# First block of a recommender kernel: 20 of its 39 embedding rows fetched by one-hot matrix products

## The edit

The host sorts the fields so that the twenty small tables come first, and permutes ids and weights with them. In block 0 the rows of those twenty fields are no longer fetched by POOL. Each small table is padded to 1280 rows and loaded whole as 10 cuts of 128 rows (`small`, 1.64 MB for all twenty). An id is taken apart into its place in a cut (low 7 bits) and its cut (the rest). PE spreads the places over the partitions (20 bf16 products), DVE compares them with the partition number into one-hot matrices, PE multiplies these by the table cuts (20 fp32 products of 160 columns), and DVE masks the 10 candidate rows by the id's cut and adds them up into `rows_kept`. POOL fetches fields 20 to 38 alone in block 0; from block 1 on all 39 fields are fetched as before. The roundings into `sel`, `w0h`, `w1h` and `w1x` and the copy of the folded squares go from DVE to ACT. Further loads are added to SP's queue, ahead of the weights.

```diff
@@ -94,7 +94,15 @@
 FIRST_FIELDS = 20
+CUTS = 10
+HOT_AT = (0, 1, 2, 3, 5)
+HOTS = FIRST_FIELDS // len(HOT_AT)
+FOUND_AT = (6, 7, 0, 1, 2, 3, 5)
+FOUNDS = -(-FIRST_FIELDS // len(FOUND_AT))
 LAY_OUT_AT = (27, 34)
 GATHER_AT = (30, 54)
 GATHER_END = 30
@@ -199,7 +207,7 @@
     return fold
-def build(nc, ids, tables, sel_in, fold_in, w0a_in, w0b_in, w1_in, dense_in, top1_in, b1_in, top2_in, b2_in,
+def build(nc, ids, tables, places_in, small_in, counts_in, sel_in, fold_in, w0a_in, w0b_in, w1_in, dense_in, top1_in, b1_in, top2_in, b2_in,
           top3_in, eye_in, out):
     events = plan()
     n_ev = len(events)
@@ -296,11 +304,22 @@
         b1 = sb("b1", [P, TOP1 // P])
         b2 = sb("b2", [P, TOP2 // P])
         y_row = sb("y_row", [1, P + BATCH])
+        counts = sb("counts", [P, 1 + CUTS])
+        places = sb("places", [FIRST_FIELDS, P], I32)
+        place_i = sb("place_i", [FIRST_FIELDS, P], I32)
+        place_b = sb("place_b", [FIRST_FIELDS, P], BF16)
+        eye_b = sb("eye_b", [FIRST_FIELDS, FIRST_FIELDS], BF16)
+        cut_i = sb("cut_i", [P, FIRST_FIELDS], I32)
+        cut = sb("cut", [P, FIRST_FIELDS])
+        cut_hot = sb("cut_hot", [P, FIRST_FIELDS, CUTS])
         x_dram = nc.dram_tensor("x_dram", (RING, 2, CH1, COLS), F32, kind="Internal").ap()
         stage_sel = maps[:].rearrange("p a d b -> p (a d b)")[0:KR, 0:CH0 * P]
         stage_w0a = products[:, 1, 0:CH0 * MAPS]
         stage_w0b = products[:, 0, 0:CH0 * MAPS]
+        small = products[:, 2:6, :].rearrange("p n c -> p (n c)")[:, 0:FIRST_FIELDS * CUTS * DIM]
+        hot = products[:, 6:9, :].rearrange("p n c -> p (n c)")[:, 0:FIRST_FIELDS * P]
+        masked = products[:, 9, :].rearrange("p (a c) -> p a c", a=2)[:, :, 0:FOUNDS * CUTS * DIM]
         stage_own = stage_w0a[0:FIELDS, OWN * MAPS:(OWN + 1) * MAPS]
         psum = ctx.enter_context(nc.psum_tensor("psum", [P, 8, BANK], F32))
@@ -310,6 +329,17 @@
...
@@ -453,11 +483,14 @@
                     load_dense(events[e - 1][1] + 1, i)
             sp.dma_start(ids_now[:], ids[0]).then_inc(ids_loaded, 16)
+            sp.dma_start(places[:], places_in).then_inc(places_loaded, 16)
+            sp.dma_start(counts[:], counts_in).then_inc(places_loaded, 16)
+            sp.dma_start(eye[:], eye_in).then_inc(places_loaded, 16)
+            sp.dma_start(small, small_in).then_inc(small_loaded, 16)
             sp.dma_start(stage_w0a, w0a_in).then_inc(w0_loaded, 16)
             sp.dma_start(stage_w0b, w0b_in).then_inc(w0_loaded, 16)
             sp.dma_start(fold[:], fold_in).then_inc(w0_loaded, 16)
             sp.dma_start(stage_sel, sel_in).then_inc(sel_loaded, 16)
-            sp.dma_start(eye[:], eye_in).then_inc(sel_loaded, 16)
             sp.dma_start(w1[:].rearrange("p c m -> p (c m)"), w1_in).then_inc(w1_loaded, 16)
             sp.dma_start(ids_all[:], ids.rearrange("b p f -> p b f")).then_inc(all_loaded, 16)
             sp.dma_start(top1[:], top1_in).then_inc(top_loaded, 16)
@@ -527,7 +560,7 @@
                     gather(f)
             pool.wait_ge(ids_loaded, 16)
-            for f in range(FIELDS):
+            for f in range(FIRST_FIELDS, FIELDS):
                 gather(f)
             pool.wait_ge(laid_out[0], 1)
             pool.wait_ge(laid_out[1], 1)
@@ -540,7 +573,11 @@
             def lay_out(b, part, i):
                 lo, hi = FIELD_PARTS[part]
-                dve.wait_ge(gathered[part], 16 * (hi - lo) * (b + 1) + i * (16 * (hi - lo)))
+                here = b == 0 and part == 0
+                if here:
+                    dve.wait_ge(kept, len(FOUND_AT))
+                else:
+                    dve.wait_ge(gathered[part], 16 * (hi - lo) * (b + part) + i * (16 * (hi - lo)))
                 if b > 0:
                     dve.wait_ge(filled, through("fills", first["T", QUARTERS * b - 1], i))
                 if b + 1 < BLOCKS:
@@ -548,6 +585,10 @@
                     flat = ids_all[:].rearrange("p b f -> p (b f)")
                     dve.tensor_copy(ids_now[:, lo:hi], flat[:, at:at + hi - lo] if isinstance(i, int) else
                                     flat[:, bass.ds(at, hi - lo)])
+                if here:
+                    dve.tensor_copy(rows_kept[:, :, FIELDS:FPAD],
+                                    rows_kept[:, :, HALF:HALF + 1]).then_inc(laid_out[part], 1)
+                    return
                 if lo <= HALF < hi:
                     dve.tensor_copy(rows_kept[:, :, FIELDS:FPAD], rows_df[:, :, HALF:HALF + 1])
                 dve.tensor_copy(rows_kept[:, :, lo:hi], rows_df[:, :, lo:hi]).then_inc(laid_out[part], 1)
@@ -643,36 +684,65 @@
                 if (q, at) == CUR_LAST and b > 0:
                     sum_last(1, feat_c, 0, b - 1, i, cur_ready, cur_part, cur_feats)
+            def place_hot(n):
+                dve.wait_ge(placed, n + 1)
+                dve.tensor_scalar(hot[:, n * HOTS * P:(n + 1) * HOTS * P], psum[:, HOT_AT[n], :], counts[:, 0:1],
+                                  None, ALU.is_equal).then_inc(hot_ready, 1)
+            def keep(g):
+                lo, hi = g * FOUNDS, min(FIRST_FIELDS, (g + 1) * FOUNDS)
+                n = hi - lo
+                dve.wait_ge(found, g + 1)
+                dve.tensor_tensor(masked[:, g % 2, 0:n * CUTS * DIM].rearrange("p (f d) -> p f d", d=DIM),
+                                  psum[:, FOUND_AT[g], 0:n * CUTS * DIM].rearrange("p (f d) -> p f d", d=DIM),
+                                  cut_hot[:, lo:hi, :].rearrange("p f c -> p (f c)").unsqueeze(2)
+                                  .to_broadcast([P, n * CUTS, DIM]), ALU.mult).then_inc(masked_ready, 1)
+                dve.wait_ge(masked_ready, g + 1)
+                dve.tensor_reduce(rows_kept[:, :, lo:hi].rearrange("p d f -> p f d"),
+                                  masked[:, g % 2, 0:n * CUTS * DIM].rearrange("p (f c d) -> p f d c", f=n, d=DIM),
+                                  AX.X, ALU.add).then_inc(kept, 1)
+            dve.memset(feat_d[0:NEXT, :], 0.0).then_inc(setup_v, 1)
+            dve.wait_ge(places_loaded, 48)
+            dve.tensor_copy(eye_b[:], eye[0:FIRST_FIELDS, 0:FIRST_FIELDS])
+            dve.tensor_scalar(place_i[:], places[:], P - 1, None, ALU.bitwise_and).then_inc(place_ready, 1)
+            dve.wait_ge(place_ready, 1)
+            dve.tensor_copy(place_b[:], place_i[:]).then_inc(place_ready, 1)
+            dve.wait_ge(ids_loaded, 16)
+            dve.tensor_scalar(cut_i[:], ids_now[:, 0:FIRST_FIELDS], 7, None,
+                              ALU.logical_shift_right).then_inc(cut_ready, 1)
+            dve.wait_ge(cut_ready, 1)
+            dve.tensor_copy(cut[:], cut_i[:]).then_inc(cut_ready, 1)
+            dve.wait_ge(cut_ready, 2)
+            dve.tensor_tensor(cut_hot[:], cut[:].unsqueeze(2).to_broadcast([P, FIRST_FIELDS, CUTS]),
+                              counts[:, 1:].unsqueeze(1).to_broadcast([P, FIRST_FIELDS, CUTS]),
+                              ALU.is_equal).then_inc(cut_ready, 1)
+            for n in range(len(HOT_AT)):
+                place_hot(n)
             dve.memset(act2[:], 0.0).then_inc(top2_act, 1)
             dve.memset(xsel[:].bitcast(F32), 0.0)
             dve.memset(w1x[NEXT:P, 1, :].bitcast(F32), 0.0)
-            dve.memset(feat_d[0:NEXT, :], 0.0).then_inc(setup_v, 1)
-            w0h_flat = w0h[:].rearrange("p c m -> p (c m)")
-            w0l_flat = w0l[:].rearrange("p c m -> p (c m)")
-            rest_l = slice(REST_AT[1], REST_AT[1] + REST)
-
             dve.wait_ge(w0_loaded, 48)
             dve.tensor_tensor(stage_w0a, stage_w0a, stage_w0b, ALU.add).then_inc(setup_v, 1)
             dve.wait_ge(setup_v, 2)
             dve.tensor_scalar(stage_w0a, stage_w0a, 0.5, None, ALU.mult).then_inc(setup_v, 1)
-
-            dve.wait_ge(sel_loaded, 32)
-            dve.tensor_copy(sel[:].rearrange("p s m -> p (s m)"), stage_sel).then_inc(sel_ready, 1)
-            dve.wait_ge(folded, 1)
-            dve.tensor_copy(stage_own, acc[0][0:FIELDS, 0:MAPS]).then_inc(setup_v, 1)
-            dve.wait_ge(setup_v, 4)
-            dve.tensor_copy(w0h_flat, stage_w0a).then_inc(setup_v, 1)
+            dve.wait_ge(cut_ready, 3)
+            for g in range(len(FOUND_AT)):
+                keep(g)
+            w0h_flat = w0h[:].rearrange("p c m -> p (c m)")
+            w0l_flat = w0l[:].rearrange("p c m -> p (c m)")
+            rest_l = slice(REST_AT[1], REST_AT[1] + REST)
             dve.wait_ge(w1_loaded, 16)
             dve.tensor_copy(w1x[0:NEXT, 1, :], w1[0:NEXT, HALF, :])
-            dve.tensor_copy(w1x[:, 0, :], w1[:, HALF, :]).then_inc(setup_v, 1)
-            for n, c in enumerate(split_chunks):
-                dve.tensor_copy(w1h[:, n], w1[:, c:c + PAIR, :]).then_inc(setup_v, 1)
-            dve.wait_ge(setup_v, 6 + len(split_chunks))
+            dve.wait_ge(w_high, len(split_chunks) + 2)
             for n, c in enumerate(split_chunks):
                 dve.tensor_tensor(w1l[:, n], w1[:, c:c + PAIR, :], w1h[:, n].bitcast(F32), ALU.subtract)
```

(58 more changed lines are left out.)

## What the kernel has to compute

```python
e = jnp.stack([tbl_f[ids[:, f]] for f in range(39)], axis=1)          # (1024, 39, 16), written out in the original
z0 = jnp.einsum('bid,bjd->bdij', e, e).reshape(B, D, 39 * 39)
cur0 = jax.nn.relu(jnp.einsum('bdk,kl->bld', z0, W0))                 # 128 maps
next_h, direct0 = jnp.split(cur0, 2, axis=1)
z1 = jnp.einsum('bid,bjd->bdij', e, next_h).reshape(B, D, 39 * 64)
cur1 = jax.nn.relu(jnp.einsum('bdk,kl->bld', z1, W1))
z = jnp.sum(jnp.concatenate([direct0, cur1], axis=1), axis=-1)
h = jnp.concatenate([z, dense_ctx], axis=1)
h = jnp.maximum(h @ W_top1 + b_top1, 0.0)
h = jnp.maximum(h @ W_top2 + b_top2, 0.0)
y = h @ W_top3
```

## Where the time went without the edit

| | before |
|---|---|
| time, median of 3 (lowest to highest) | 814.29 us (812.99 to 820.65) |
| profiled execution, its own time | 814.05 us |
| its span in the trace | 812.0 us |
| mean granted clock of PE | 0.966 of full |
| busy share PE, DVE, POOL, ACT | 92%, 82%, 70%, 59% |
| row fetches on POOL (L478) | 312, 317.3 us busy, 1017 ns each |
| chain that ended last, by engine | PE 90%, POOL 5%, issue 2% |
| DMA moved | 177.43 MB, 219 GB/s mean |

### One profiled run, no edit

One profiled execution on the slowest core, in us unless ns is written; L12 is line 12 of the kernel. 1 busy time (PEld: TensorE's weight loads), 2 busy tenths in 40 slices (PEclk: granted clock), 3 DMA queues, 4 the chain that ended last, 5 costly groups with the idle time before them and its releaser, 6 DMA issues.

```text
span 812.0 us, 10199 instructions
## 1 busy us (share of the span) xinstructions
PE 747.9 (92%) x2790; PEld 488.9 (60%) x2790; DVE 669.0 (82%) x622; ACT 479.9 (59%) x661; POOL 570.3 (70%) x436
## 2 busy tenths in 40 slices
PE   1018999999999999999999999999999999999997
PEld 1005556666666667666666667666666667666664
DVE  4006789997989889997989889997989889998984
ACT  0016456776667666766666667766666666666651
POOL 6767717888878887888878887888878874334341
PEclk8557999999999999999999999999999999999999
DMA  6008989899898999899899979999798989999690
GB/s 204 7 15 230 237 210 261 239 244 237 215 265 221 232 213 268 229 248 243 197 251 249 245 184 255 245 237 254 212 268 207 238 213 257 232 246 258 189 266 16
DMA packets 70927, 177.43 MB, mean 219 GB/s; under 512 B 22542, under 2 KB 27918, under 8 KB 70775
## 3 DMA queue, kind: packets, MB, share of 16 engines
q1 hardware_dynamic: 60919, 174.57, 83.1%
q0 software_dynamic: 9984, 2.58, 3.3%
HBM read 174.43 MB, written 2.63 MB: 218 GB/s over the span
## 4 chain that ended last, share of the span: by engine, by line
PE 90%; POOL 5%; issue 2%; DVE 1%; ACT 1%; DMA 0%; ACTq 0%
PE psum L855 38%; PE psum L897 14%; PE psum L865 11%; PE psum L904 7%; PE psum L837 6%; PE psum L872 6%; POOL rows L478 5%; PE psum L811 2%; PE psum L830 2%; PE psum L819 2%; PE psum L881 1%; PE psum L888 1%; PE psum L889 1%; PE psum L783 1%; DVE products L568 0%
## 5 line engine op out<-in xcount | busy, mean ns | idle before, releaser
L568 DVE TENSOR_TENSOR products<-products,psum 128x1024 f32<-128x1024 f32 x320 | 380.2, 1215 | 19.8 <-ACT psum L720 15.3
L478 POOL DMA_INDIRECT rows<-tbl_dram,ids_now x312 | 317.3, 1017 | 86.3 <-issue 72.5
L855 PE MATMUL psum<-products,w 128*128 128x512 f32 x728 | 343.7, 594 | 2.4 <-DVE products L568 2.4
L487 POOL TENSOR_TENSOR zl<-products,zh 128x1024 fp32r<-128x1024 f32 x90 | 214.2, 2380 | 120.9 <-ACT zh L707 120.5
L855 PEld LDWEIGHTS psum<-products,w 128*128 128x128 f32 x728 | 137.6, 189 | 111.4 <-issue 94.0
L701 ACT ACTIVATE zh<-psum 128x1024 fp32r<-128x1024 f32 (+1 forms) x128 | 117.3, 917 | 107.1 <-PE psum L837 107.1
L707 ACT CAST zh<-products 128x1024 fp32r<-128x1024 f32 x122 | 124.6, 1045 | 69.6 <-DVE products L568 69.6
L576 DVE TENSOR_TENSOR zl<-psum,zh 128x1024 fp32r<-128x1024 f32 x96 | 117.1, 1220 | 16.8 <-ACT psum L702 16.7
L702 ACT ACTIVATE psum<-psum 128x1024 f32<-128x1024 f32 (+1 forms) x128 | 116.2, 908 | 0.8
L897 PE MATMUL psum<-zh,w1h 128*128 128x512 f32 x244 | 108.2, 443 | 0.0
L837 PE MATMUL psum<-xsel,sel 104*128 104x512 f32 (+1 forms) x224 | 99.8, 517 | 3.8 <-DVE xsel L558 1.9
(11 more groups left out here) (62 smaller groups left out, 615.6 us busy)
## 6 DMA issues: line engine op xcount, KB each, us to landing
products<-x_dram SPq DMA_DIRECT2D x320, 256.0 KB, 5.5
products<-x_dram SPq DMA_DIRECT2D x640, 128.0 KB, 5.7
rows<-tbl_dram,ids_now POOLq DMA_INDIRECT x312
x_dram<-xrows SPq DMA_DIRECT2D x32, 80.0 KB
w<-w_dram SPq DMA_DIRECT2D x1, 1280.0 KB, 9.3
top<-top_dram SPq DMA_DIRECT2D x2, 512.0 KB, 10.5
products<-w0a_dram SPq DMA_DIRECT2D x1, 448.0 KB, 3.5
products<-w0b_dram SPq DMA_DIRECT2D x1, 448.0 KB, 4.0
```

Of the source, the lines that this page charges most:

```text
L478: pool.indirect_dma_start(rows[:, f * DIM:(f + 1) * DIM], None, tables[f], bass.IndirectOffsetOnAxis(ap=ids_now[:, f:f + 1], axis=0)).then ...
L487: pool.tensor_tensor(zl[:, lo(e), :], products[:, prod(e), :], zh[:, half(e), :].bitcast(F32), ALU.subtract).then_inc(low_p, 1)
L568: dve.tensor_tensor(to, to, hid[:, tile % 2:tile % 2 + 1, :].to_broadcast([P, PAIR, COLS]), ALU.mult).then_inc(multiplied, 1)
L855: ins = pe.matmul(acc[tile % 2], w1[:, c + n, :], products[:, prod(e), n * COLS:(n + 1) * COLS], start=(opens(e) and n == 0), stop=(closes ...
```

## On the chip

Change in run time: -3.1%.

The changed kernel takes 790.08 us, median of 4 runs (787.11 to 794.27), against 814.67 us (812.99 to 820.65) for the kernel before: ratio 0.969, 95% interval 0.9644 to 0.9736, faster. The profiled execution took 787.11 us and spans 785.2 us.

The account below looks back on a forecast made before the run. POOL's 39 row fetches were taken to bind up to 54.5 us, PE afterwards; with 20 removed, the nineteenth lands at 30.2, plus 0.7 us delay, layout near 31.2, gain 23.3 us: 791 us, range 787 to 797 us.

Parts of the forecast that it names:

- The mechanism: Opening: POOL's 39 row fetches bind up to 54.5 us; the change removes 20 of them, at 1.25 us of POOL each.
- the added work stayed under the fetches: Opening: what is added must fit under 31 us; DVE is through near 26 to 29 us, close under the fetches.
- The sum for the opening: Opening: nineteenth fetch in place at 30.2, fetches delayed 0.7 us, layout near 31.2 instead of 54.5, gain 23.3 us.
- the landing time of 2.27 us: Nineteenth fetch: issued from 27.03 to 27.97, with 2.27 us to land it is in place at 30.2.
- delay the fetches by 0.7 us: Loads in the opening: extra 1.64 MB at 330 GB/s lengthen them by 5 us, estimated to delay fetches by 0.7 us.
- Everything after moves up as a whole: After the opening: PE carries the chain, its work is left alone, and everything moves up as a whole.
- Prices of the added work: Opening: 11.6 us on DVE; on PE 5.7 us, or 11.5 at the lower clock.
- the 0.61 assumed: DVE in the opening: half of a 1024-column operation's 1220 ns, for 5 comparisons, 7 maskings and 7 reductions, 11.6 us.
- a folding product of 0.23 us: PE in the opening: 0.23 us each (3.21 for 14); 20 products of 160 columns take 5.7 us, 11.5 at lower clock.
- DVE's finish: DVE in the opening: table near 9 us, weights near 13, 3 us of subtractions at the end, through near 26 to 29.

## Afterwards

### Why the prediction was right, and where it missed

**The main cause.** Before the first transpose POOL fetched the rows of 39 fields, one every 1.25 us, while everything else was ready at 17.4 us. The change leaves 19, and PE's first transpose starts 25.64 us earlier (29.29 against 54.93 us), out of 26.8 us between the two traces. With the 20 fetches left out of the old kernel, zeros in the place of their rows and nothing else changed, it took 789.99 us, as the changed kernel does (790.08); with them put back into the changed kernel it took 813.85 us.

**Time.** 791 us was predicted, from 787 to 797; 790.08 was measured. The mechanism held, and the added work stayed under the fetches, as forecast: with the work that finds the 20 rows left out (the products, comparisons, maskings and reductions), the transpose moved by 0.03 us (two differences of 0.3 us in the last fetch cancel in it). That the time fits to 0.9 us is luck. The forecast was a gain of 23.3 us, all in the opening. The two traces differ by 26.8 us, 25.64 of them in the opening, so the forecast left out 2.3 us there and 1.2 behind it. The medians differ by only 24.6 us, because the profiled execution of the changed kernel was the fastest of its four (787.11 to 794.27 us).

**The sum for the opening was off by 2.3 us, and that was three steps.** The prediction had the layout of the fetched rows begin near 31.2 us, a gain of 23.3 us; the last rows landed at 28.62 us where it had 30.9.
1. It added the landing time of 2.27 us to the end of the nineteenth fetch (27.97). The chain counts that time from the fetch's start (27.03): 0.94 us too much, from a misread row.
2. It had the added loads of 1.64 MB delay the fetches by 0.7 us. The loads did grow, and the fetches came earlier: the nineteenth started at 26.04 us instead of 27.03. The sign of this term was wrong. The loads alone do not make a fetch slow: with the same loads and without the work that finds the 20 rows, no fetch between 4 and 21 us took more than 0.95 us, and the old kernel's slowest (1.78 us, at 16.21 us) came when DMA's share had fallen to 0.09. Apart from the first, every fetch of over 1.0 us (up to 2.22, instead of 0.94) stands beside DVE's preparation of the weights: 8 to 18 us in the old order; 13.0 and 26.0 us in the changed kernel; 21.7 and 23.0 us with the row-finding work left out; 13.0, 24.9 and 26.7 us with the roundings back on DVE; 25.4 and 27.9 us with the 20 fetches put back. The fetches that lie wholly beside the comparisons, maskings and reductions kept to 0.94 or 0.95 us. The change moved most of the roundings to ACT and put the subtractions at 25 to 28 us, where only the last two fetches meet them (0.94 and 1.17 us); the forming of the weights cost one fetch of 1.52 us. But not each fetch beside that preparation is slow: in two of the six traces the forming of the weights cost no fetch anything. DVE's weight work was not taken away alone in any run, so this link is shown by coincidence in time over six traces, not isolated, and what decides whether a fetch is caught stays open.
3. The last landing took 2.58 us, 0.31 more than the 2.27 assumed (0.23 of it is POOL's own part, 1.17 against 0.94), which gives a little back: 0.94 + 0.7 + 0.99 - 0.31 = 2.3 us.

**"Everything after moves up as a whole" missed 1.2 us.** Behind its first short gap, 2.4 us of waiting for DVE, PE's clock fell to half for some 3 us in the old kernel and not in the changed one. All of the 1.2 us is lost there: a DVE product shortly behind this place starts 1.24 us earlier in the changed kernel, counted from the first transpose, and one 670 us later 1.21 us. The clock stayed full in the three traces where the first transpose began at 29.26, 29.29 and 29.69 us and fell in those where it began at 31.34, 54.69 and 54.93 us; the gap was the same in all six. It is thus not the work of finding the rows that keeps it up (one of the three had none, one was the old kernel with fewer fetches). In the three where it fell it had also risen sooner, to a mean of 0.75 to 0.80 in the stretch from 10 to 15 us behind the first transpose, against 0.68 to 0.71. So when the clock rose within PE's work goes with whether it fell; there is one trace of each kernel, and the cause was not tried.

**Prices of the added work.** Predicted 11.6 us on DVE; measured 14.3: comparisons 0.68 us each (3.38 for 5) and maskings 0.65, near the 0.61 assumed, but reductions of 480 elements 0.97. PE took 8.25 us for the 20 fp32 products (0.41 each), at a granted clock of 1.00, where 5.7 was assumed at full clock from a folding product of 0.23 us. That unit was not a fixed one: the same 14 folding products took 3.21 us behind an idle PE in the old kernel and 1.72 us right behind the 20 products in the changed one, both at a granted clock of 1.00. DVE's finish was put at 26 to 29 us and came at 28.35: in the range, at its far end. That the slack was thin is shown by the run with the roundings back on DVE, which pushed the first transpose by 2.05 us to 31.34 us.

### What to carry to other kernels

Where an engine issues one small fetch per item ahead of everything else, count the items: their number times the pitch in the timeline is the price of the opening, and idle engines can pay for fewer of them, even by a much larger load and products of one-hot matrices. Work that goes under such a chain needs its own sum up to the last wait on each engine, as here 0.30 us was left, and one part of the change, the roundings moved to ACT, kept it under, worth 2.05 us of the opening. When adding up a chain, look at which instruction's start a DMA piece is counted from.

### What was not expected of the hardware

- A row fetch on POOL normally takes 0.94 us, with 0.30 us to the next, under heavy loads as without: 9 fetches in a row kept to it in the changed kernel between 14.8 and 25.7 us, with 332 GB/s from 15 to 20 us and 29 GB/s from 20 to 25 us. Beside DVE operations that copy or scale from SBUF to SBUF or read two SBUF inputs it took, often but not every time, up to 2.22 us (issued at 25.41 us, in the changed kernel with all 39 fetches). Without the work that finds the rows, the fetches issued at 12.92 and 14.17 us took 0.94 us each beside such operations from 13.17 to 14.92 us.
- The Trainium skill, "SBUF — State Buffer", section "SBUF: two separate sides", says that a DVE copy of fp32 from SBUF to SBUF locks GpSimd out of the port by which it writes DMA descriptors; its subsection "A bandwidth-pool intuition that's wrong (but worth ruling out)" says that the block lasts until about 115 ns after the DVE operation ends. Five of the 17 fetches of over 1.0 us (the first of each trace aside) agree, such as these two: the fetch of 12.99 us ended at 14.51, 0.15 us behind a scaling that ended at 14.36; with the roundings on DVE one issued at 24.92 ended at 26.43, 0.12 us behind a copy that ended at 26.31. The other twelve do not fit copies and scalings alone: the fetch of 2.22 us above ended at 27.63, and only subtractions with two SBUF inputs stood beside most of it. The section names such operations too, as a lock against a GpSimd operation that reads SBUF; which lock it was no run here tells apart.
- Behind the same gap of 2.4 us PE's granted clock fell from 1.0 to 0.50 for some 3 us in three of the six traces and stayed full in the other three, as told above. Between the old and the changed kernel this makes 1.2 us.
